# Expert stage of a two-layer decoder: gelu applied twice by ScalarE, weights split in four pieces by ScalarE and VectorE, gathers awaited by halves

### What does this kernel compute?

```python
def _L0_ffn_ref(x, Ws, bs, W1, b1, W2, b2):     # W1: 8 x 256 x 1024, W2: 8 x 1024 x 256
    N = B * S                                    # 8192 tokens, k = N / E = 1024
    xf = x.reshape(N, D)
    route_prob = jax.nn.softmax(xf @ Ws + bs, axis=-1).T
    route_vals, routes = jax.lax.top_k(route_prob, k)
    xin = xf[routes]
    h = jax.nn.gelu(jnp.einsum('ekd,edf->ekf', xin, W1) + b1[:, None, :])
    out = jnp.einsum('ekf,efd->ekd', h, W2) + b2[:, None, :]
    out = out * route_vals[..., None]
    final = jnp.zeros((N, D), dtype=x.dtype).at[routes.reshape(-1)].add(out.reshape(-1, D))
    return final.reshape(B, S, D)
```

### Which lines change?

- The weights of an expert are split in four pieces of 128x1024 (two of w1, two of w2). ScalarE copies the high part of each and VectorE subtracts for the low part; GpSimd splits nothing any more. One piece stands after each of the four Y steps of the second half, where all stood after the second. Ahead of the first tile the transposes of its rows stand between the second and the third piece.
- ScalarE applies the gelu twice to each hidden block in PSUM: once to the full-precision tile, once straight to the high part. VectorE's cast for it goes.
- The gathers signal by halves of four row blocks each, and the transposes of a half wait for its own four.

```diff
--- before.py
+++ after.py
@@ -1675,12 +1675,12 @@
         yps = [pb(f"y{j}") for j in range(2)]
         s_w = [sem(f"weights_loaded{u}") for u in range(2)]
         s_idx, s_idxo, s_val = sem("gather_indices_copied"), sem("scatter_indices_copied"), sem("values_copied")
-        s_g = [sem(f"rows_gathered{u}") for u in range(2)]
+        s_g = [[sem(f"rows_gathered{u}_half{h}") for h in range(2)] for u in range(2)]
         s_sc = sem("rows_scattered")
         s_b = [sem(f"biases_loaded{u}") for u in range(2)]
         s_wh, s_wl = sem("weight_highs_made"), sem("weight_lows_made")
         s_gt, s_gth, s_gtc = sem("rows_transposed"), sem("transpose_highs_made"), sem("transposes_split")
-        s_h, s_ha, s_hh, s_hc = sem("hidden_made"), sem("hidden_activated"), sem("hidden_highs_made"), sem("hidden_split")
+        s_h, s_ha, s_hc = sem("hidden_made"), sem("hidden_activated"), sem("hidden_split")
         s_y, s_yb, s_yo = sem("outputs_made"), sem("outputs_biased"), sem("outputs_weighted")
         s_fence = sem("fence")
 
@@ -1701,13 +1701,14 @@
 
                 if k == 0 and nxt_tile:
                     s.append(("GT", (nt // 2) % 2, nt % 2))
-                if k == 1 and half == 1 and nxt_expert:
-                    s.append(("SPW", 1 - u))
+
+                if half == 1 and nxt_expert:
+                    s.append(("SPW", 1 - u, k))
             if half == 0 and nxt_expert:
                 s.append(("LDB", 1 - u))
             return s
 
-        pre = [("GATHER", 0), ("LDW", 0), ("LDB", 0), ("SPW", 0), ("GT", 0, 0)]
+        pre = [("GATHER", 0), ("LDW", 0), ("LDB", 0), ("SPW", 0, 0), ("SPW", 0, 1), ("GT", 0, 0), ("SPW", 0, 2), ("SPW", 0, 3)]
         first = sum((tile(t, t > 0, True, True) for t in range(4)), [])
         body = sum((tile(t, True, True, True) for t in range(4)), [])
         turns = (2 * E - 8) // 4
@@ -1716,6 +1717,13 @@
 
         def kinds(s):
             return [s[0]]
+
+        def piece(n):
+
+            full, parts = ((full1, w1), (full2, w2))[n // 2]
+            rows = full.shape[1] // 2
+            at = slice(rows * (n % 2), rows * (n % 2) + rows)
+            return full[:, at, :], [[t[:, at, :] for t in parts[u]] for u in range(2)]
 
         with nc.Block() as block:
             @block.sync
@@ -1724,7 +1732,7 @@
                     if s[0] == "LDW":
                         u = s[1]
 
-                        wait(sp, s_wl, wk.count("LDW", 0, 2))
+                        wait(sp, s_wl, wk.count("LDW", 0, 4))
                         e = wk.count("LDW")
                         sp.dma_start(full1[:, :, :], w1_in[bass.ds(e, 1), :, :].rearrange("a (c p) f -> p (a c) f", p=P)).then_inc(s_w[u], 16)
                         sp.dma_start(full2[:, :, :], w2_in[bass.ds(e, 1), :, :].rearrange("a (c p) f -> p (a c) f", p=P)).then_inc(s_w[u], 16)
@@ -1748,7 +1756,7 @@
                     pool.sem_inc(s_fence, 1)
                     for k in range(NH):
                         pool.indirect_dma_start(xg[u][:, k, :], None, xn_rows,
-                                                bass.IndirectOffsetOnAxis(ap=idx_in[u][:, k:k + 1], axis=0)).then_inc(s_g[u], 16)
+                                                bass.IndirectOffsetOnAxis(ap=idx_in[u][:, k:k + 1], axis=0)).then_inc(s_g[u][k // TC], 16)
 
                 def emit(wk, s):
                     k = s[0]
@@ -1762,12 +1770,6 @@
                             pool.sem_inc(s_fence, 1)
                             gather(wk, wk.count("EX") + 1, 1 - u)
                         nc.gpsimd.tensor_copy(idx_out[u][:, :], index[:, bass.ds(wk.count("EX"), 1), :].rearrange("p a h -> p (a h)")).then_inc(s_idxo, 1)
-                    elif k == "SPW":
-                        u = s[1]
-                        for n, (t, full) in enumerate(((w1, full1), (w2, full2))):
-
-                            pool.wait_ge(s_wh, wk.count(k, 0, 2) + (n + 1))
-                            nc.gpsimd.tensor_tensor(t[u][1][:, :, :].bitcast(F32R), full[:, :, :], t[u][0][:, :, :], ALU.subtract).then_inc(s_wl, 1)
                     elif k == "Y":
                         u, half, j = s[1:]
                         if half == 0 and j == 0:
@@ -1793,8 +1795,7 @@
                     if k == "GT":
                         u, half = s[1:]
 
-                        if half == 0:
-                            pe.wait_ge(s_g[u], 16 * NH * gathered(wk, u))
+                        pe.wait_ge(s_g[u][half], 16 * TC * gathered(wk, u))
                         wait(pe, s_gtc, wk.count(k, 0, DC))
                         for c in range(DC):
                             for j in range(TC):
@@ -1805,7 +1806,7 @@
                         if f == 0:
 
                             if half == 0:
-                                pe.wait_ge(s_wl, wk.count("EX", 0, 2))
+                                pe.wait_ge(s_wl, wk.count("EX", 0, 4))
                                 pe.wait_ge(s_b[u], 32 * loaded(wk, u))
                             pe.wait_ge(s_gtc, wk.count("GT", 0, DC))
 
@@ -1854,9 +1855,24 @@
 
                         wait(act, s_hc, wk.count(k, -1))
                         act.wait_ge(s_h, wk.count(k, 1))
-                        nc.scalar.activation(hidden[f % 2][:, :], hps[f % 4][:, 0:TC * P], ACT.Gelu_apprx_tanh,
-                                             bias=b1[u][:, f:f + 1]).then_inc(s_ha, 1)
+
+                        for to in (hidden[f % 2][:, :], hT[half][0][:, f, :].bitcast(F32R)):
+                            ins = nc.scalar.activation(to, hps[f % 4][:, 0:TC * P], ACT.Gelu_apprx_tanh, bias=b1[u][:, f:f + 1])
+                        ins.then_inc(s_ha, 1)
+                    elif k == "SPW":
+                        u, n = s[1:]
+                        if n == 0:
+                            act.wait_ge(s_w[u], 32 * loads_before(wk))
+
+                            wait(act, s_y, wk.count("Y", -1))
+                        full, parts = piece(n)
+                        nc.scalar.activation(parts[u][0].bitcast(F32R), full, ACT.Copy).then_inc(s_wh, 1)
                     wk.done(k)
+
+                def loads_before(wk):
+
+                    n = wk.n.get("SPW", 0) // 8 + 1
+                    return n if wk.i is None else wk.i + n
 
                 run_units(act, emit, kinds, pre, first, body, turns, last, post)
 
@@ -1867,11 +1883,10 @@
                     if k == "EX":
                         nc.vector.tensor_copy(val[s[1]][:, :], value[:, bass.ds(wk.count("EX"), 1), :].rearrange("p a h -> p (a h)")).then_inc(s_val, 1)
                     elif k == "SPW":
-                        u = s[1]
-
-                        dve.wait_ge(s_w[u], 32 * loads_before(wk, u))
-                        for t, full in ((w1, full1), (w2, full2)):
-                            nc.vector.tensor_copy(t[u][0][:, :, :].bitcast(F32R), full[:, :, :]).then_inc(s_wh, 1)
+                        u, n = s[1:]
+                        dve.wait_ge(s_wh, wk.count(k, 1))
+                        full, parts = piece(n)
+                        nc.vector.tensor_tensor(parts[u][1].bitcast(F32R), full, parts[u][0], ALU.subtract).then_inc(s_wl, 1)
                     elif k == "GT":
                         for c in range(DC):
 
@@ -1881,9 +1896,6 @@
                     elif k == "H":
                         u, half, f = s[1:]
                         dve.wait_ge(s_ha, wk.count(k, 1))
-                        nc.vector.tensor_copy(hT[half][0][:, f, :].bitcast(F32R), hidden[f % 2][:, :]).then_inc(s_hh, 1)
-
-                        dve.wait_ge(s_hh, wk.count(k, 1))
                         nc.vector.tensor_tensor(hT[half][1][:, f, :].bitcast(F32R), hidden[f % 2][:, :], hT[half][0][:, f, :],
                                                 ALU.subtract).then_inc(s_hc, 1)
                     elif k == "Y":
@@ -1898,11 +1910,6 @@
                         c = TC * half + j
                         nc.vector.tensor_scalar(yo[u][:, c, :], yb[j % 2][:, :], val[u][:, c:c + 1], None, ALU.mult).then_inc(s_yo, 1)
                     wk.done(k)
-
-                def loads_before(wk, u):
-
-                    n = wk.n.get("SPW", 0) // 2 + 1
-                    return n if wk.i is None else wk.i + n
 
                 run_units(dve, emit, kinds, pre, first, body, turns, last, post)
 
```

### Where does the old version spend its time?

How to read it: one execution, slowest core, us unless ns; L and a number is a source line. 1 busy time by engine, 2 the same in 40 slices (tenths; PEclk the granted TensorE clock), 3 DMA queues, 4 the chain that set the end, 5 groups by cost and what they waited for, 6 DMA issues and landing times. The chain is left out here.

```text
span 4628.6 us, 113465 instructions
## 1 busy us (share of the span) xinstructions
PE 4229.8 (91%) x39303; PEld 3745.2 (81%) x39304; DVE 3209.3 (69%) x11566; ACT 2180.6 (47%) x5451; POOL 1528.8 (33%) x1545
## 2 busy tenths in 40 slices
PE   4999999999799999657999787999899999999998
PEld 4999999999688888546888676888778888888887
DVE  4555555555488888666776786999867767767776
ACT  2665666566467666301222344888643332333232
POOL 2222222222255555304564455888730000000000
PEclk9999999999999999757999898999999999999999
DMA  2000000000122222103333211222220000000000
GB/s 76 22 24 24 20 20 24 24 20 19 46 68 71 70 67 74 32 0 92 79 80 50 68 65 59 82 78 81 73 64 10 19 10 19 10 19 10 10 15 10
DMA packets 190319, 197.78 MB, mean 43 GB/s; under 512 B 18304, under 2 KB 180496, under 8 KB 189968
## 3 DMA queue, kind: packets, MB, share of 16 engines
q1 hardware_dynamic: 172912, 160.84, 11.4%
q0 software_dynamic: 17152, 33.57, 3.2%
HBM read 135.62 MB, written 58.72 MB: 42 GB/s over the span
## 5 line engine op out<-in xcount | busy, mean ns | idle before, releaser
L423 POOL TENSOR_TENSOR xattn_prob<-xattn_prob,xattn_nmax 128x512 f32<-128x512 f32 x512 | 533.4, 1053 | 335.7 <-DVE xattn_nmax L625 332.2
L625 DVE CUSTOM_DVE_ANT_0 xattn_prob<-xattn_s,xattn_maskadd 128x128 f32<-128x128 f32 x2048 | 454.8, 283 | 46.8 <-PE xattn_s L486 39.3
L586 ACT ACTIVATE xattn_probT<-xattn_t 128x512 f32<-128x512 f32 x512 | 305.7, 597 | 242.6 <-PE xattn_t L506 239.1
L2191 ACT ACTIVATE moe_hT<-moe_h 128x512 fp32r<-128x512 f32 x272 | 171.9, 632 | 504.8 <-DVE moe_h L2278 504.8
L936 ACT ACTIVATE attn_prob<-attn_prob,attn_nmax 128x128 f32<-128x128 f32 x1024 | 397.1, 397 | 17.8 <-DVE attn_nmax L976 17.8
L2293 DVE SCALAR_TENSOR_TENSOR moe_acc<-moe_d,moe_comb,moe_acc 128x256 f32<-128x256 f32 x960 | 397.0, 476 | 0.0
L834 POOL TENSOR_TENSOR attn_prob<-attn_prob,attn_rinv 128x512 f32<-128x512 f32 x256 | 259.8, 1041 | 401.7 <-DVE attn_rinv L982 401.7
L2151 PE MATMUL moe_d<-moe_wdown_high,moe_hT 128*128 128x256 f32 x1088 | 314.1, 289 | 36.3 <-DVE moe_acc L2293 35.1
L506 PE MATMUL xattn_t<-ident,xattn_prob 128*128 128x128 f32 x2048 | 328.1, 283 | 5.0 <-ACT xattn_probT L586 4.6
L572 ACT ACTIVATE xattn_prob<-xattn_prob 128x512 f32<-128x512 f32 x512 | 321.9, 629 | 8.7 <-POOL xattn_prob L423 8.7
L2280 DVE TENSOR_TENSOR moe_hT_lo<-moe_h,moe_hT 128x512 fp32r<-128x512 f32 x272 | 188.5, 693 | 189.8 <-ACT moe_hT L2191 189.8
(11 more groups left out here) (349 smaller groups left out, 13393.4 us busy)
## 6 DMA issues: line engine op xcount, KB each, us to landing
xattn_cs<-ctx SPq DMA_DIRECT2D x64, 256.0 KB, 3.4
x_after_xattn<-xattn_xout SPq DMA_DIRECT2D x128, 128.0 KB, 2.1
expert_w_full<-L_ffn_W SPq DMA_DIRECT2D x16, 1024.0 KB, 6.3
attn_xs<-x SPq DMA_DIRECT2D x32, 256.0 KB, 2.7
attn_xres<-x SPq DMA_DIRECT2D x64, 128.0 KB, 2.1
x_after_attn<-attn_xout SPq DMA_DIRECT2D x64, 128.0 KB, 1.7
xattn_xs<-x_after_attn SPq DMA_DIRECT2D x32, 256.0 KB, 2.7
xattn_maskraw<-mask_Bx1xSxS_ik SPq DMA_DIRECT2D x64, 128.0 KB, 2.3
```

The costliest lines, as they stand in the source:

```text
L423: nc.gpsimd.tensor_tensor(prob[g][:, hs, :], prob[g][:, hs, :], nmax[g][:, hs].unsqueeze(2).to_broadcast([P, 4, P]), ALU.subtract).then_in ...
L586: nc.scalar.activation(probT[g % 2][h][:, :, :].rearrange("p h q -> p (h q)"), t_ps[:, :], ACT.Copy).then_inc(s_ptc, 1)
L625: nc.vector.tensor_tensor_reduce(out=prob[g][:, head, :], in0=s_ps[g % 2][head // 4][:, P * (head % 4):P * (head % 4) + P], in1=maskadd[u] ...
```

### What were the times without the change?

| what | value |
|---|---|
| time, median of 3 (lowest to highest) | 4631.11 us (4630.63 to 4635.87) |
| the profiled execution: its time, its span | 4630.25 us, 4628.6 us |
| busy, whole span | PE 4229.8 us (91%), DVE 3209.3 (69%), ACT 2180.6 (47%), POOL 1528.8 (33%) |
| stretch of the expert stage | about 2111 to 2545 us of the span |
| ACT gelu, 128x512 from PSUM (L1857) | 128 times, mean 688 ns |
| ACT copy, 128x512 from PSUM (L1851) | 32 times, mean 596 ns |
| DVE high hidden part, cast 128x512 (L1884) | 128 times, 114.8 us, mean 897 ns |
| DVE low hidden part, subtraction 128x512 (L1887) | 128 times, 99.1 us, mean 774 ns |
| DVE bias of an output tile, 128x256 (L1896); its weighting (L1899) | 64 times, mean 423 ns; 64 times, mean 367 ns |
| POOL low weight part, subtraction 128x2048 (L1770) | 16 times, 74.5 us, mean 4783 ns |
| granted clock of TensorE, 2400 to 2500 us | 0.97 |

### What was expected?

The prediction took TensorE to set the expert stage's end, idle at its start and at seven changes of expert. 4631.1 - 4.3 (start) - 6.5 (changes) = 4620.3 us, range 4612 to 4628.

### What happened to the run time?

About level: a run takes 0.39% less time than it did.

The changed kernel took 4614.38 us (median of 5 runs, 4612.53 to 4619.11) against 4631.42 us (median of 5, 4630.63 to 4636.75): a ratio of 0.9961 with a 95% interval of 0.9946 to 0.9975, or 17.0 us less. The profiled execution took 4619.11 us, span 4617.4 us, and is the slowest of its five.

The account below looks back on a forecast made before the run.

Parts of the forecast that it names:

- the sum: Whole kernel: 4631.1 less 4.3 at the expert stage's start and 6.5 at the changes of expert gives 4620.3 us.
- Start: Start of the expert stage: first hidden product at 2128.5 instead of 2132.89, saving 4.3 us.
- Changes of expert: Seven changes of expert: hidden-part wait (10.9 us) goes, weight wait stays; 16 us idle in place of 22.7, saving 6.5.
- The wait that stays: TensorE at seven changes of expert: fourth weight piece behind VectorE's last output tile, about 2.3 us each, 16 us.
- The second gelu: Expert stage, ScalarE: 0.69 us more brings it to some 14 us of a 25 us tile, off the path.
- The strongest rival: Expert stage: ScalarE falls behind, holds each of 16 tiles 1 us, changes cost the same; 4643 us; slower given 0.04.

### Why the time fell by more than was forecast

The forecast was 4620.3 us (10.8 us less) within 4612 to 4628; 4614.4 us came out. The direction and the range held, and the sum was short by 6 us.

**Main cause.** TensorE sets the pace of the expert stage and stood still at its start and at the seven changes of expert. In the kernel before GpSimd subtracted the low weight parts, 9.3 us for two tensors, and in that time VectorE stood still: a cast of 0.42 us lasted 9.85 us, the hidden blocks behind it came late, and at six of the seven changes TensorE waited a second time, 1.7 to 1.9 us for them after 1.4 to 1.7 us for the weights. With GpSimd's subtractions gone the second wait is gone, and from the first hidden product to the last output product the stage takes 399.8 and 398.0 us in two profiles in place of 406.1 and 406.4. The start, counted from the copy that ends the routing, takes 18.6 in place of 23.6 us. Together that is 12.5 us (7.4 and 5.1, means of two profiles each), of the 17.0 us by which the median fell. The Trainium skill (page "SBUF — State Buffer", section "SBUF: two separate sides") says that VectorE and GpSimd share one pair of ports under a lock held for a whole instruction, which a VectorE instruction wants when it runs in a two-port mode, or, against a GpSimd instruction that reads SBUF, when it has two inputs in SBUF. The runs here agree with that: the cast from SBUF (9.85 us) and the subtraction with two inputs in SBUF (10.73 us for one at the last change of the kernel before; 10.72 us for two in the kernel that only got the second gelu) were held, and before the first expert a subtraction with one input in PSUM took its usual 0.69 us while GpSimd subtracted. By the page the lock goes to the instruction that starts first. The profile's starts do not show that: in both profiles of the kernel before, at all seven changes, the held VectorE instruction starts 0.2 to 0.5 us ahead of GpSimd's.

**Start, forecast 4.3 us: measured 5.1 us.** The forecast let the first product follow the landing of the weights by one copy on ScalarE and six subtractions on VectorE. It did: ScalarE's copies of 1024 elements take 1.0 us and VectorE's subtractions 1.2 us, against estimates of 1.0 and 1.3. The forecast gave the halved wait for the gathers no price, though its chain holds only with it. With the wait for all eight row blocks put back the start took 21.4 us, so the halved wait gives 2.8 us of the gain. Another 1.0 us is that even the eighth block then lands 15.4 us after the copy that ends the routing, where it was 16.4 in the kernel before: there GpSimd's last two gathers took 1.45 and 1.53 us beside VectorE's casts of the weights, against 0.95 us for most others and for the last one of the kernel with the whole wait. The same section of the Trainium skill's page "SBUF — State Buffer" says that a VectorE instruction in a two-port mode, such as an fp32 copy within SBUF, keeps GpSimd from writing the descriptors of a DMA; these numbers agree. Beside VectorE's subtractions the picture is mixed: the last gather took 1.86 us in the changed kernel and 0.95 us in the one with the whole wait, so what lengthens a gather there stays open. The last 1.2 us are the shorter way from the transposes to the first product, 6.0 in place of 7.2 us.

**Changes of expert, forecast 6.5 us: measured 7.4 us.** The wait that stays was sized at 16 us and is 15.2 us in seven, for the reason forecast: VectorE makes the fourth low part behind the bias and the weighting of the last output tile. With that piece alone moved one output tile earlier the kernel took 4593.3 us, TensorE waited for nothing between 2136 and 2508 us, and the stretch fell to 374.2 us. The waits fell by 7.5 us (22.7 to 15.2). The falls of the clock cost 1.7 us more (7.65 against 5.95 us, means of two profiles). That leaves about 1.6 us, which fits six fewer restarts (7 for 13): the wait is counted from the end of a matmul of 0.28 us that would have been followed after 0.12 us, which hides 0.16 us, and the second matmul after a wait starts 0.33 and not 0.23 us after the first, 0.10 us. Six times 0.26 us is 1.6 us. The bare 374.2 us check the sum: with 22.7 us of waits, 6.0 us of clock and 13 restarts (3.4 us) they make 406.3 us, with 15.2, 7.7 and 1.8 us (7 restarts) 398.9 us, and the means measured are 406.3 and 398.9 us. The forecast had only the waits. That it came within 0.9 us here is luck in part: the clock and the restarts, which it left out, nearly cancel.

**The second gelu, forecast as off the path: right, but it is not needed.** With one gelu and VectorE's casts put back beside the four-piece split the kernel took 4614.8 us, as the changed one; a cast took a mean of 0.46 us. The gelu by itself, with the weights still split by GpSimd, reached 4614.3 us as well: it leaves the start at 23.7 us but brings the stretch to 394.4 us. VectorE is still held there, but less work is left behind, and the second wait shrinks from 10.9 to 4.0 us, where the four-piece split takes it away whole. So the two parts work on the same stall, and their gains must not be added. By itself the gelu even does more at the changes (11.9 us against 7.4). Its waits, 1.4 to 1.8 us with 0.5 to 0.8 us behind at six changes and 2.5 us at the last, left the granted clock at 1.00 in its one profile, while the changed kernel's waits of 2.0 to 2.3 us were followed by a fall to 1.2 GHz at four and five of seven changes, 1.7 us each.

**The strongest rival, ScalarE falling behind with 1.38 us a block and holding each tile: did not happen.** TensorE waited for ScalarE nowhere in the stage, and with the fourth piece early it was busy without a gap under the same load.

**The step that failed: the sum held nothing outside the two places.** The forecast added up the start and the changes of expert alone, and 12.5 us are shown in these. A further 2.8 us lie after the expert stage, in code that is the same: two profiles of the kernel before have 2089.6 and 2089.3 us from the last output product to the end, two of the changed one 2086.7 and 2086.5. The last stage's wait for VectorE's accumulation is 35.1 us before and 31.3 and 31.9 after. Its cause stays open: the clock lost there up to the last products is 15.4 us in both profiles of before and 15.4 and 13.8 us after, so it explains neither. About 2 us more, up to the 17.0 us of the medians, can't be placed. The routing ended 1.7 us later in the profiles of the changed kernel than in those of the kernel before, so these show 13.7 us of gain, and the executions without a profile leave no rows.

### What carries over to other kernels?

When GpSimd and VectorE work at the same time, even on different buffers, look for an instruction that takes twenty times its usual duration (9.85 against 0.42 us) and ask what another engine ran in just that time; taking away the instruction that holds cures it, giving the held engine less to catch up shortens it, and doing both does not pay twice. Then read what the next wait hangs on: here one list position of one 1.2 us instruction at each of seven changes was worth 21 us, more than the whole change. A short wait of TensorE cost its length, about a quarter of a microsecond to restart, and at times a spell at half clock.

### What did the runs show of the hardware that was not expected?

- A VectorE subtraction with both inputs in SBUF is held behind a GpSimd subtraction as a cast is: two took 10.72 us in place of 1.4.
- Two GpSimd subtractions issued back to back, 4.8 us each, held one VectorE instruction through both. The size of the held instruction did not matter: a VectorE copy of 128x8, which takes 0.17 us in the changed kernel, took 3.93 us and ended with GpSimd's second subtraction.
- Waits of TensorE of only 2.0 to 2.3 us were followed in four and five of seven cases by a granted clock at half its level, 1.7 us lost each time; single waits of 1.4 to 1.8 us with 0.5 to 0.8 us behind them by none of six. In the kernel before, pairs of 1.4 to 1.7 and 1.7 to 1.9 us were followed by it in three and two of six cases, and the single wait of 2.5 us at the last change in both profiles; with the second gelu alone the same 2.5 us were not.
- Code that the change does not touch, behind the expert stage, took 2.6 to 8 us less in all six profiles of kernels that differ from the one before; no row explains it.
